# Strengths spread over the partitions by TensorE instead of DMA broadcasts; inverse decays stored without their pair products, which GpSimd forms in the recurrence

**Profile.** One profiled execution on the slowest core, in us unless ns is written; L12 is line 12 of the kernel. 1 busy time (PEld: TensorE's weight loads), 2 busy tenths in 40 slices (PEclk: granted clock), 3 DMA queues, 4 the chain that ended last, 5 costly groups with the idle time before them and its releaser, 6 DMA issues.

```text
span 745.4 us, 16363 instructions; the slowest of 8 cores (722.9 to 745.4 us)
## 1 busy us (share of the span) xinstructions
PE 632.5 (85%) x6062; PEld 456.0 (61%) x6062; DVE 509.4 (68%) x1299; ACT 318.7 (43%) x983; POOL 417.8 (56%) x490
## 2 busy tenths in 40 slices
PE   3967787737889999999999999999998979799963
PEld 1433343325667777778778677776676656568653
DVE  3487868574447767757757768767777768756394
ACT  1566666542536554454444445444344433221100
POOL 7175848484267467667677677676384836441000
PEclk8999799976899999999999999999999999999996
DMA  8267999989552363263353242242121210070000
GB/s 251 65 171 221 218 224 207 198 207 339 202 179 92 109 200 114 72 199 123 106 197 111 91 157 86 72 157 80 65 87 58 87 57 2 2 310 3 0 1 7
DMA packets 57315, 95.50 MB, mean 128 GB/s; under 512 B 3570, under 2 KB 38259, under 8 KB 54804
## 3 DMA queue, kind: packets, MB, share of 16 engines
q1 hardware_dynamic: 55220, 90.78, 38.1%
q10 hardware_dynamic: 2016, 3.67, 4.1%
HBM read 65.83 MB, written 27.82 MB: 126 GB/s over the span
## 4 chain that ended last, share of the span: by engine, by line
PE 53%; DVE 10%; issue 4%; ACT 3%; POOL 2%; DVEq 0%; POOLq 0%
PE ps L695 18%; PE ps L690 5%; PE ps L680 4%; PE ps L737 4%; PE ps L701 3%; PE ps L758 2%; PE ps L706 2%; PE ps L719 2%; PE ps L743 2%; DVE p_top L1567 2%; DVE p_zw L1573 2%; DVE p_gp L1027 2%; PE ps L884 1%; ACT p_cols L920 1%; PE ps L1417 1%
## 5 line engine op out<-in xcount | busy, mean ns | idle before, releaser
L1190 POOL TENSOR_TENSOR p_wd<-p_wd,p_rows 128x128 f32<-128x128 f32 (+2 forms) x95 | 107.7, 1133 | 69.1 <-DVE p_wd L1027 69.1
L695 PE MATMUL ps<-p_wd,p_gp 128*128 128x128 f32 x672 | 112.3, 288 | 3.4 <-POOL p_wd L1190 3.4
L920 ACT ACTIVATE p_rows<-ps 128x256 f32<-128x256 f32 x128 | 51.5, 403 | 148.5 <-PE ps L680 148.5
L194 PE MATMUL ps<-p_xT,p_w 128*128 128x512 f32 (+1 forms) x256 | 104.7, 566 | 11.1 <-DVE p_y L271 6.2
L1027 DVE TENSOR_TENSOR p_gp<-ps,keep_mn 128x256 f32<-128x256 f32 x224 | 102.0, 491 | 6.8 <-PE ps L690 6.8
L271 DVE SCALAR_TENSOR_TENSOR p_y<-ps,p_cw,p_y 128x511 f32<-128x511 f32 (+2 forms) x144 | 79.1, 605 | 33.8 <-ACT p_y L218 33.5
L695 PEld LDWEIGHTS ps<-p_wd,p_gp 128*128 128x128 f32 x672 | 89.5, 192 | 17.9 <-issue 9.9
L194 PEld LDWEIGHTS ps<-p_xT,p_w 128*128 128x128 f32 x256 | 49.9, 208 | 68.2 <-issue 51.6
L1190 POOL TENSOR_TENSOR p_state<-p_state,p_decay 128x512 f32<-128x512 f32 x60 | 77.1, 1284 | 6.9 <-DMA p_decay<-scratch_ac 6.9
L1027 DVE TENSOR_TENSOR p_u<-ps,p_ru 128x128 f32<-128x128 f32 x128 | 37.2, 291 | 56.1 <-PE ps L695 54.9
L1190 POOL TENSOR_TENSOR p_ru<-p_rows 128x128 f32<-128x128 f32 x128 | 60.8, 476 | 23.1 <-ACT p_kt L920 22.3
(11 more groups left out here) (191 smaller groups left out, 1283.3 us busy)
## 6 DMA issues: line engine op xcount, KB each, us to landing
p_decay<-scratch_ac SPq DMA_DIRECT2D x15, 1024.0 KB, 5.5
p_w<-wpack SPq DMA_DIRECT2D x16, 512.0 KB, 12.1
p_ia<-scratch_ia SPq DMA_DIRECT2D x14, 512.0 KB, 3.7
p_ke<-scratch_ke SPq DMA_DIRECT2D x14, 512.0 KB, 4.6
scratch_ia<-p_ia SPq DMA_DIRECT2D x3, 2048.0 KB, 24.4
scratch_ke<-p_ke SPq DMA_DIRECT2D x3, 2048.0 KB, 19.2
p_strength<-scratch_beta ACTq DMA_DIRECT2D x14, 256.0 KB, 9.3
p_kk<-scratch_kk SPq DMA_DIRECT2D x14, 256.0 KB, 4.9
```

The lines of the kernel that those rows point to most:

```text
L194: mm = nc.tensor.matmul(ps[:, u % BANKS, 0:n], w[hg % 2][:, what, k, hh, :], xT[:, k, lo:S], start=(k == 0), stop=(k == KT - 1))
L695: return nc.tensor.matmul(out, lhsT, rhs, start=False, stop=True, skip_group_check=True)
L920: copy = lambda o, i: nc.scalar.activation(o, i, ACT.Copy)
L1190: mul = lambda o, a, b: nc.gpsimd.tensor_tensor(o, a, b, ALU.mult)
```

**Timings so far.**

| what | value |
| --- | --- |
| time, median of 3 | 743.72 us (741.58 to 758.05) |
| profiled execution | 747.26 us; span 745.4 us on its slowest core |
| PE busy | 632.5 us (85%) |
| PE weight load busy | 456.0 us (61%) |
| DVE busy | 509.4 us (68%) |
| ACT busy | 318.7 us (43%) |
| POOL busy | 417.8 us (56%) |
| DMA | 95.50 MB, mean 128 GB/s |
| PE busy from 240 to 400 us | 150.88 us of 160 |
| POOL busy from 240 to 400 us | 105.92 us of 160 |

**Reference program.**

```python
q = silu(conv(x @ Wq.T)); k = silu(conv(x @ Wk.T)) * SCALE; v = silu(conv(x @ Wv.T))
a = sigmoid(x @ Wa.T + ba)            # decay: per token, head and value channel
beta = sigmoid(x @ Wb.T + bb)         # strength: per token and head
def step(St, (kt, qt, vt, at, bt)):
    err = einsum('bhij,bhj->bhi', St, kt) - vt
    Sn = at[..., None] * St - (bt[..., None] * err)[..., None] * kt[:, :, None, :]
    ot = einsum('bhij,bhj->bhi', Sn, qt)
x = layernorm(x + (layernorm(out) * g) @ Wo.T)
x = layernorm(x + ffn(x))             # ternary weights, top 102 of 1024
```

**Change tried.** Strengths: the store of `beta` to HBM and its 16 broadcast loads go; TensorE multiplies a column of the identity, broadcast, with `beta` into a PSUM bank, and ScalarE copies it to `strength`. Inverse decays: `ia` keeps only the four own slots, in `project`, in HBM and in `recur`, so the stored and loaded bytes of `ia` are halved; the pair products that `project` itself needs go to `j01` and `j23`. In `recur` ScalarE copies the own slots to `cols`, and GpSimd forms the two pair products of each leaf, straight into `cols`, by the new `pairs`; `prepare` waits for it. An unused tile keeps the later buffers where they were.

```diff
@@ project
-        ia.append(sb(f"ia{i}", [P, STEPS, 2, LEAF, HG]))
+        ia.append(sb(f"ia{i}", [P, STEPS, LEAF, HG]))
-        sp.dma_start(scratch["beta"], beta[:, :]).then_inc(sig["beta_out"], 16)
-        sp.wait_ge(sig["beta_out"], 16)
-        for h in two:
-            sp.dma_start(strength[h][:, :], scratch["beta"][h:h + 1, :].broadcast_to([P, S])).then_inc(sig["strength"][h], 16)
+        def strength_rows(h):
+
+            if h == 0:
+                pe.wait_ge(sig["beta"], 1)
+            else:
+                pe.wait_ge(sig["strength"], h)
+            nc.tensor.matmul(ps[:, XB, :], ident[0:H, h:h + 1].broadcast_to([H, P]), beta[:, :], start=True, stop=True).then_inc(sig["strength_mm"], 1)
...
+                if what == Q:
+                    strength_rows(h)
...
-            if h >= 1 and h + 1 < H:
-                act.wait_ge(sig["kt"], h)
-                act.dma_start(strength[(h + 1) % 2][:, :], scratch["beta"][h + 1:h + 2, :].broadcast_to([P, S])).then_inc(sig["strength"][(h + 1) % 2], 16)
+            act.wait_ge(sig["strength_mm"], h + 1)
+            if h - 1 > 0:
+                act.wait_ge(sig["kt"], h - 1)
+            nc.scalar.activation(strength[h % 2][:, :], ps[:, XB, :], ACT.Copy).then_inc(sig["strength"], 1)
...
-        for tile in (ia[0], ke[0], ia[1], ke[1]):
+        for tile in (ke[0], ke[1]):
             nc.gpsimd.memset(tile[:, :, :, :, :], 0.0).then_inc(sig["zeroed"], 1)
...
-            mul(a[:, :, 1, 0], a[:, :, 0, 0], a[:, :, 0, 1]).then_inc(sig["pair"], 1)
-            mul(a[:, :, 1, 2], a[:, :, 0, 2], a[:, :, 0, 3]).then_inc(sig["pair"], 1)
+            mul(j01[:, :, :], a[:, :, 0], a[:, :, 1]).then_inc(sig["pair"], 1)
+            mul(j23[:, :, :], a[:, :, 2], a[:, :, 3]).then_inc(sig["pair"], 1)
@@ recur, TensorE, prepare(m)
             pe.wait_ge(sig["ci"], m + 1)
+            if m == 0:
+                pe.wait_ge(sig["unused"], 1)
+            pe.wait_ge(sig["pairs"], m + 1)
@@ recur, ScalarE, by_rows(m)
-            copy(cols[:, m % 2, 0, :].rearrange("p (g x) -> p g x", g=GROUPS), ia[n % 2][:, :, s].rearrange("p g r h -> p g (r h)"))
+            copy(cols[:, m % 2, 0, :].rearrange("p (g x) -> p g x", g=GROUPS)[:, :, 0:X], flat(ia[n % 2][:, :, LEAF * s:LEAF * s + LEAF]))
@@ recur, GpSimd
+        def pairs(m):
+
+            if m >= STEPS:
+                return
+            n, s = divmod(m, LEAVES)
+            if s == 0:
+                pool.wait_ge(sig["chunk_in"][n % 2], 64 * (n // 2) + 128)
+            if m - 1 > 0:
+                pool.wait_ge(sig["ct_mm"], m - 1)
+            t, slots = LEAF * s, cols[:, m % 2, 0, :].rearrange("p (g r h) -> p g r h", g=GROUPS, h=HG)
+            mul(slots[:, :, LEAF:SLOTS:PAIR], ia[n % 2][:, :, t:t + LEAF:PAIR], ia[n % 2][:, :, t + 1:t + LEAF:PAIR]).then_inc(sig["pairs"], 1)
...
                 for ahead in prepared_in(m):
+                    pairs(ahead + 1)
                     writes_to(ahead)
```

More of the change, by code:

```diff
@@ L80, in project @@
     pr = [sb(f"pr{i}", [P, S // 2]) for i in two]
+    j01, j23 = sb("j01", [P, STEPS, HG]), sb("j23", [P, STEPS, HG])
     j3, j4 = sb("j3", [P, STEPS, HG]), sb("j4", [P, STEPS, HG])
@@ L95, in project @@
     ORDER = [(K, 0), (V, 0), (Q, 0), (A, 0), (A, 1), (A, 2), (A, 3), (K, 1), (V, 1), (Q, 1), (K, 2), (V, 2), (Q, 2), (K, 3), (V, 3), (Q, 3)]
-    sig = signals(sem, "p1_", "x_in projected beta_mm beta_exp beta_step beta nba beta_out ones zeroed a_exp ia y tap conv silu kt pr g_mm ke pair j4 al vr d_step ac ac_mm ac_ev ac_out cio", "w_in strength stored")
+    sig = signals(sem, "p1_", "x_in projected beta_mm beta_exp beta_step beta nba strength_mm strength ones zeroed a_exp ia y tap conv silu kt pr g_mm ke pair j4 al vr d_step ac ac_mm ac_ev ac_out cio", "w_in stored")
     NX = 16 * 6
@@ L109, in store @@
         src = tile[hg % 2]
-        src = src[:, :, :, :, :].rearrange("p (c l) b t h -> p c (l b t h)", c=CHUNKS) if name in ("ia", "ke") else \
+        src = src[:, :, :, :, :].rearrange("p (c l) b t h -> p c (l b t h)", c=CHUNKS) if name == "ke" else \
             src[:, :, :, :].rearrange("p (c l) t h -> p c (l t h)", c=CHUNKS)
@@ L131, in sync @@
         hooks["masks"](sp)
-        sp.wait_ge(sig["beta"], 1)
-        sp.dma_start(scratch["beta"], beta[:, :]).then_inc(sig["beta_out"], 16)
-        sp.wait_ge(sig["beta_out"], 16)
-        for h in two:
-            sp.dma_start(strength[h][:, :], scratch["beta"][h:h + 1, :].broadcast_to([P, S])).then_inc(sig["strength"][h], 16)
         for hg in range(GROUPS):
@@ L150, in sync @@
                 hooks["other_groups"](sp)
-            sp.wait_ge(sig["pair"], 3 * hg + 2)
+            sp.wait_ge(sig["ia"], HG * hg + HG)
             out("ia", ia)
@@ L200, in tensor @@
         key_products(H - 1)
+        pe.wait_ge(sig["strength"], H)
         for _ in range(24):
@@ L289, in inverse_decays @@
             if j == 0:
-                dve.wait_ge(sig["zeroed"], 4)
                 if 64 * (hg // 2 - 1) + 64 > 0:
@@ L296, in inverse_decays @@
                     dve.wait_ge(sig["cio"], hg - 1)
-            nc.vector.tensor_scalar(ia[par][:, :, 0, :, j], ex[h % HG][:, :].rearrange("p (m t) -> p m t", t=LEAF),
+            nc.vector.tensor_scalar(ia[par][:, :, :, j], ex[h % HG][:, :].rearrange("p (m t) -> p m t", t=LEAF),
                                          1.0, IA_MAX, ALU.add, ALU.min).then_inc(sig["ia"], 1)
@@ L342, in decayed_keys @@
             pool.wait_ge(sig["silu"], 3 * h + 1)
-            pool.wait_ge(sig["strength"][h % 2], 16 * (h // 2) + 16)
+            pool.wait_ge(sig["strength"], h + 1)
             if hh == 0:
-                pool.wait_ge(sig["zeroed"], 4)
+                pool.wait_ge(sig["zeroed"], 2)
                 if 64 * (hg // 2 - 1) + 64 > 0:
@@ L359, in products @@
             pool.wait_ge(sig["ia"], 4 * hg + 4)
-            mul(a[:, :, 1, 0], a[:, :, 0, 0], a[:, :, 0, 1]).then_inc(sig["pair"], 1)
-            mul(a[:, :, 1, 2], a[:, :, 0, 2], a[:, :, 0, 3]).then_inc(sig["pair"], 1)
+            if 3 * (hg - 1) + 3 > 0:
+                pool.wait_ge(sig["vr"], 3 * (hg - 1) + 3)
+            mul(j01[:, :, :], a[:, :, 0], a[:, :, 1]).then_inc(sig["pair"], 1)
+            mul(j23[:, :, :], a[:, :, 2], a[:, :, 3]).then_inc(sig["pair"], 1)
             pool.wait_ge(sig["pair"], 3 * hg + 2)
@@ L364, in products @@
                 pool.wait_ge(sig["al"], hg)
-            mul(j4[:, :, :], a[:, :, 1, 0], a[:, :, 1, 2]).then_inc(sig["j4"], 1)
+            mul(j4[:, :, :], j01[:, :, :], j23[:, :, :]).then_inc(sig["j4"], 1)
+            mul(j3[:, :, :], j01[:, :, :], a[:, :, 2]).then_inc(sig["pair"], 1)
         def output_decays(hg):
[L369 to L373, removed]
+            a, b = (x[:, STEPS - OUT // LEAF:] for x in (ia[hg % 2], j23))
             out = cio[:, hg]
             nc.gpsimd.memset(out[:, :, 3], 1.0)
-            nc.gpsimd.tensor_scalar(out[:, :, 2], last[:, :, 0, 3], 1.0, None, ALU.mult)
-            nc.gpsimd.tensor_scalar(out[:, :, 1], last[:, :, 1, 2], 1.0, None, ALU.mult)
-            mul(out[:, :, 0], last[:, :, 0, 1], last[:, :, 1, 2]).then_inc(sig["cio"], 1)
+            nc.gpsimd.tensor_scalar(out[:, :, 2], a[:, :, 3], 1.0, None, ALU.mult)
+            nc.gpsimd.tensor_scalar(out[:, :, 1], b, 1.0, None, ALU.mult)
+            mul(out[:, :, 0], a[:, :, 1], b).then_inc(sig["cio"], 1)
         def values(hg):
@@ L384, in values @@
             pool.wait_ge(sig["silu"], 12 * hg + 11)
-            mul(v[:, :, 1], v[:, :, 1], a[:, :, 0, 0]).then_inc(sig["vr"], 1)
-            mul(v[:, :, 2], v[:, :, 2], a[:, :, 1, 0]).then_inc(sig["vr"], 1)
+            mul(v[:, :, 1], v[:, :, 1], a[:, :, 0]).then_inc(sig["vr"], 1)
+            mul(v[:, :, 2], v[:, :, 2], j01[:, :, :]).then_inc(sig["vr"], 1)
             mul(v[:, :, 3], v[:, :, 3], j3[:, :, :]).then_inc(sig["vr"], 1)
@@ L492, in recur @@
     ke = [sb(f"ke{i}", [P, GROUPS, LEAVES, 2 * LEAF, HG]) for i in two]
-    ia = [sb(f"ia{i}", [P, GROUPS, LEAVES, 2 * LEAF, HG]) for i in two]
+    ia = [sb(f"ia{i}", [P, GROUPS, CHUNK, HG]) for i in two]
     vr = [sb(f"vr{i}", [P, GROUPS, CHUNK, HG]) for i in two]
@@ L506, in recur @@
     gc, gx = sb("gc", [P, 2, GROUPS * CHUNK]), sb("gx", [P, HG, 2 * CHUNK])
+    sb("unused", [P, 2 * GROUPS * CHUNK * HG])
     norms["ahead"] = used
@@ L530, in recur @@
     HALVES = (range(0, 2), range(2, 4))
-    sig = signals(sem, "p2_", "decay_in consts cleared pk1 pk2 first u ci ct_mm ct_ev gb_mm gm ru wn wold zd z0 scaled_near found_near scaled_far found_far gx_mm gx_ev gc_mm gc_ev ut_mm ut_a ut_v t2_mm ur_a ur_v bs_mm bs_a bs_v bt_mm up_mm st sa dpq pqadd pqd bsq_mm bsq_ev btq_mm pb_ev pb psum out xt_in ones abs sums_mm thr tern piece_out wg_in gate_mm gate gate_out", "chunk_in piece_in")
```

(19 more changed lines are left out.)

**After the run.** New time over old: 1.0206, so slower.

The changed kernel takes 757.69 us (median of 4 runs, 757.04 to 759.42). The ratio to the kernel before is 1.0206, with a 95% interval of 1.0168 to 1.0244: it is slower by some 15 us. The interval is clear of 1, but it holds 1.02, so whether the loss is more than 2% is left open. In some executions of any of these kernels the cores of a die show a lower clock and take longer; the ratios here compare runs without that, so that of the four runs of the kernel before (median 748.51 us) 741.58 and 743.72 us count, while the medians are those of all runs.

What follows compares the result with a forecast made beforehand. The recurrence was taken as most of the span, bound by TensorE working in order (busy 150.88 us of 160). Terms: 743.7 + 22 + 2 - 5 + 1 = 764 us; predicted 763 us, range 746 to 782.

Steps and rivals of the forecast that it cites:

- Step 7: Recurrence: TensorE's transposes of `cols` wait for `pairs` behind GpSimd's 128x768 product, 1.0 to 1.5 us a chunk over twelve chunks.
- a lag of 0.5 us: GpSimd, nearly back to back in steps 3 to 6: three earlier `pairs` push its 128x768 product by 0.5 or so.
- Step 1: Recurrence: transposes wait for `pairs` behind a product ending at 251.04 us, against transposes at 250.57; some 0.7 us a chunk.
- ScalarE's halved copy: Recurrence: the halved copy on ScalarE gives back perhaps 0.15 us, within about 1.8 us a chunk.
- The chunks with outputs: Four chunks of the recurrence where TensorE's steps are longer: 2 us counted in all.
- The recurrence in sum: About 1.8 us a chunk over twelve chunks, about 22 us, plus 2 us for the four chunks with outputs.
- The start: First chunk: halved `ia` stores and loads bring data and `decay` sooner; at most 6.9 us, 5 taken off.
- the projections: 16 more TensorE products and ScalarE copies, mostly in idle time; ScalarE's newest-keys wait goes: 0 to +4 us, 1 taken.

**Why the prediction was right, and where its terms were off.**

**The main cause, as forecast.** The change was predicted to be slower, at 763 us (its terms add up to 764), because TensorE's transposes would wait for GpSimd's new pair products, which stand behind long products in GpSimd's order. The kernel went from 743.7 to 757.7 us (ratio 1.0206), and this is the cause: with the same pair products formed at the start of each step, ahead of the long product, the changed kernel takes 734.1 us, 23.6 us less, and is faster than the one before (ratio 0.9885). GpSimd is busy for 440.3 us in that run and for 441.0 with the change, so it is the place of the work that costs, not its amount. With the pair products formed but not waited for by TensorE the time was 736.5 us; with none formed, 739.9 us.

**Step 7, the last of a chunk.** The transposes wait for a pair product behind GpSimd's 128x768 product. The prediction gave 1.0 to 1.5 us of wait, from a long product that ended 0.70 us after the transposes used to start, 0.26 us for the new product and a lag of 0.5 us. The trace has a wait of 1.21 us and 0.30 us for the product there. The size was right; how often it is paid was not. It was multiplied by twelve chunks. In four chunks TensorE also does gate products ahead of step 7 (from 347.96 us in the rows below), and there GpSimd is in time: the pair product ends at 352.51 + 0.25 = 352.76 us, and the transposes start at 352.86 without an idle time that the trace marks (timelines of POOL and PE, changed kernel, core 0).

```profile
352.51 0.25 POOL L1201 TENSOR_TENSOR p_cols<-p_ia 128x32 f32<-128x32 f32 x1
```

```profile
347.96 1.95 PE L848 MATMUL ps<-w_xt,w_wg 128*128 128x128 f32 x16
...
352.86 0.52 PE L691 MATMUL ps<-keep_ident,p_cols 128*128 128x128 f32 x3
```

In fourteen chunks the late pair products of the steps other than step 1's cost 6.4 us, where the prediction had 1.0 to 1.5 us in each of twelve. This is the difference between the changed kernel (438.68 us for the fourteen chunks on core 0) and one with pair products late in step 0 alone (432.27).

**Step 1.** The transposes of step 1 wait for a pair product behind the product of `pd`. Predicted at 0.7 us, less 0.15 given back by ScalarE's halved copy, in twelve chunks. Its wait is 0.81 us, but the chunk becomes 1.0 us longer: with pair products late in step 0 alone the fourteen chunks take 14.2 us more than with all early (432.27 against 418.08). The wait pushes VectorE's work too, and with late pair products in step 0 alone TensorE then waits 0.27 us more for it in step 2. The 0.15 us fit: with no pair products a chunk was 0.07 to 0.20 us shorter than before. The term of step 1 was too small, and that of step 7 too large; that their sum comes out is luck.

**The chunks with outputs.** The prediction allowed 2 us for all four, since TensorE's steps are longer there. The three that can be measured grew by 1.4, 1.4 and 1.5 us on core 0, 4.3 us in all, and the chunk ahead of them, in which their first leaves are prepared, by 2.0 us. Longer steps give no slack to step 1, because its pair product hangs on work that starts only once the chunk's first `u` is there: the transposes at 579.80 us, in the second chunk with outputs, still waited 0.79 us for it (changed kernel, core 0).

**The recurrence in sum.** 22 + 2 = 24 us were predicted for sixteen chunks; on a core at full clock the fourteen chunks between the first and the last took 21.4 us more (417.31 to 438.68).

**The start: the step that missed.** The prediction took 5 us off for data that arrives sooner and added 1 us for the projections. In the median of the cores the first chunk, up to GpSimd's first product on `pd`, ended 2.8 us later (218.4 against 215.6 us). The transfers did bring a gain: with no pair products it ended at 212.4 us, and with strengths alone at 215.7, so the halved `ia` and what goes with it gave 3.3 us. The pair products of the changed kernel then cost 6.0 us in the first chunk (212.4 to 218.4 us). There GpSimd waits for `decay` with the next pair product behind it in its program. TensorE stood still for 4.37 us, about as long as before (4.59 us), but ahead of work that it used to do while GpSimd waited. With the pair products early the first chunk ended at 214.9 us, so 3.5 of the 6.0 us hang on their place. The prediction had no term of the start for that wait. The strengths by TensorE cost nothing that shows: alone they measured a ratio of 0.9984 (0.9944 to 1.0025).

**Why 757.7 and not 768.** Start and recurrence give 2.8 + 21.4 = 24 us on an undisturbed core, and the mean span of the cores did grow, by 18.5 us, from 734.2 to 752.7 us. The slowest core, which is the metric, grew only from 745.4 to 755.7. Before the change five cores lost some 5 us in one or two of the last chunks (41.4 us in place of 36.5), the slowest of them in two; no core of the changed kernel did. That relief was not in the prediction, so it is luck that 763 us came this near: the missed start (2.8 us later, not 4 sooner) and the relief went opposite ways. The last section shows what it is. It is read from traces, not isolated by a run.

The same holds for the gain with early pair products. On a core without such a pause the fourteen chunks take 418.1 us with them and 417.3 us before, and the first chunk ends 0.7 us sooner: next to nothing is won there. The slowest core went from 745.4 to 730.7 us mainly because no core paused.

**What to carry to other kernels.**

Work moved to an idle engine costs by its place in that engine's order: look at which instruction stands just ahead of it, when that one ends, and when the in-order consumer asks for the result. If the new work's inputs are ready long before, put it ahead of whatever waits for something late; here that turned a loss of 2% into a gain of 1%, where the gain itself came mostly from pauses that vanished. Count such a wait in each chunk by itself, since the slack differs with what else the chunk holds, and do not forget the one-time waits at the start, behind which the new instruction queues too.

**What the runs showed of the hardware.**

A product of two SBUF tiles on VectorE can be held up by GpSimd for microseconds. `p_wd<-p_u,p_rows` of 128x128 takes 0.27 to 0.29 us when it is alone. In the changed kernel (core 0) it took this long beside GpSimd's state product, which ended at 260.92 + 1.28 = 262.20 us:

```profile
260.97 1.37 DVE L1038 TENSOR_TENSOR p_wd<-p_u,p_rows 128x128 f32<-128x128 f32 x1
```

It ended 0.14 us after that product. So the row on GpSimd's next product, "idle 0.23, ended by DVE p_wd", is GpSimd waiting for something that GpSimd itself held up. The last four of these products in that chunk took 0.63, 0.63, 1.37 and 0.76 us, so short idle times of GpSimd there are no room for more work.

Holds of this length were not what made the change slower. Over the usual 0.28 us the 111 such products of core 0 took 27.6 us more in the changed kernel, 13.8 before and 13.7 with early pair products, but 29.1 with pair products that nobody reads, and that kernel had lost the slowdown.

In the kernel before, on core 1, the same product met a row of GpSimd products without a gap (timelines of DVE and POOL in a chunk with outputs):

```profile
594.08 4.45 DVE L1027 TENSOR_TENSOR p_wd<-p_u,p_rows 128x128 f32<-128x128 f32 x1
```

```profile
593.37 1.32 POOL L1190 TENSOR_TENSOR p_state<-p_state,p_decay 128x512 f32<-128x512 f32 x1
594.65 0.62 POOL L1190 TENSOR_TENSOR p_pq<-p_pq,keep_al 128x256 f32<-128x256 f32 x1
595.23 0.46 POOL L1190 TENSOR_TENSOR p_ru<-p_rows 128x128 f32<-128x128 f32 x1
595.65 1.26 POOL L1190 TENSOR_TENSOR p_state<-p_state,p_decay 128x512 f32<-128x512 f32 x1
596.87 1.52 POOL L1190 TENSOR_TENSOR p_pb<-p_pb,keep_dd 128x128 f32<-128x128 f32 x4
```

It began during the first of them and came free only after the last, at 598.53 us. On core 0 the product in the same place took 0.65 us. A VectorE product with one of its inputs in PSUM was not held beside the same GpSimd rows: `p_pq<-p_pq,ps` of 128x320 at 593.22 us took 0.49 us, as it did on core 0. TensorE stood still, and its transposes behind the pause ran slower:

```profile
599.12 0.55 PE L861 MATMUL ps<-keep_ident,p_wd 128*128 128x128 f32 x3 [3.38 <-DVE p_pq L1028]
...
600.51 1.94 PE L758 MATMUL ps<-keep_ident,p_ut 128*128 128x128 f32 x8
```

On core 0, without the pause, the eight transposes of the last row took 1.06 us. The granted clock was 0.53 from 600.4 to 602.4 us, close to the lower level of 1.2 GHz. The chunk with this pause of 3.4 us was 4.9 us longer than on core 0 (41.36 against 36.47), and at least 0.9 us of that is the slower clock (1.94 against 1.06).

The longest product of this kind was 4.45 us or more on five of the eight cores before and with the strengths alone, at most 1.98 us on all cores after the change, and 1.40 us with the pair products early. It came back on seven cores where no pair products were formed (4.45 us or more), and on one where nobody read them (5.39 us). With no pair products the core without such a product took 724.0 us and the one with three of them 740.7, which is why that run, with less work, was not faster than the one with early products (734.1 us). Where nobody read them the slowest core had none, so there it does not explain the time (736.5 us, too near for a difference to be told).

The Trainium skill, "SBUF — State Buffer", section "Who interferes with whom", says that a VectorE instruction with two SBUF inputs contends with a GpSimd instruction that reads SBUF; of VectorE's two-port modes it says that whoever issues first has the shared ports for the whole instruction and the other is blocked. The traces agree with the first (4.45 us with two SBUF inputs, 0.49 us with one) and show the product held through eight GpSimd instructions on end. No run isolates the ports as the cause.
